# Where the causal mask of the transposed scores is applied: on TensorE before the exponential, or on GpSimd after it

### What is the reference?

```python
def _attend(q, k, v, mask):
    scale = jax.lax.rsqrt(jnp.asarray(D_K, q.dtype))
    logits = jnp.einsum('bhqd,bhkd->bhqk', q, k) * scale
    if mask is not None:
        logits = jnp.where(mask, logits, jnp.asarray(NEG_INF, logits.dtype))
    w = jax.nn.softmax(logits.astype(jnp.float32), axis=-1).astype(q.dtype)
    return jnp.einsum('bhqk,bhkd->bhqd', w, v)
...
qkv = nx @ W_qkv                       # 16 heads of width 8, 2 batches, L = 512
causal = jnp.tril(jnp.ones((L, L), jnp.bool_))[None, None]
ctx = _attend(q, k, v, causal)
```

### Which lines change?

The matmul that adds the triangle to each transposed block goes, and with it the constant `mask_kq`. In its place GpSimd waits for the three exponentials of a head and writes zeros above the diagonal of the four diagonal squares in the arena, by two selects of two 128x128 squares each. The first value product of a group waits for the selects of its four heads instead of for the exponentials. `rstd_of(8)` stands behind the selects of head 22 in GpSimd's list, the later ones behind head 31.

```diff
-            pool.memset(mask_kq[:], 0.0).then_inc(k_rest, 1)
-            pool.wait_ge(k_rest, 3)
+            pool.wait_ge(k_rest, 2)
...
-            pool.affine_select(out=mask_kq[:], in_=mask_kq[:], compare_op=ALU.is_ge, fill=-BIG, base=0,
-                               pattern=[[1, P]], channel_multiplier=-1).then_inc(k_rest, 1)
...
             block_diagonal(kT1, k1bd)
-            rstd_of(8)
+
+            def causal(i, r, g):
+
+                pool.wait_ge(p_exp, 3 * i + 3)
+                for first in (0, N + 384):
+                    step = N if first == 0 else P
+                    tri = pt1[:, r, g, first:first + 2 * step].rearrange("p (a n) -> p a n", a=2)[:, :, 0:P]
+                    pool.affine_select(out=tri, in_=tri, compare_op=ALU.is_ge, fill=0.0, base=0,
+                                       pattern=[[0, 2], [1, P]], channel_multiplier=-1).then_inc(p_mask, 1)
+
+            for i in range(B * H):
+                causal(i, (i // GH) % 2, i % GH)
+                if i == H + 6:
+                    rstd_of(8)
             rstd_of(9)
...
-                    mm(ps[:, bank, at:at + n], k_st[0:ROWS, i * N + k * P:i * N + (k + 1) * P],
-                       q_st[:, i * N + k * P:(i + 1) * N], start=True, stop=False)
-                    t = mm(ps[:, bank, at:at + P], identb[:], mask_kq[:], start=False, stop=True)
+                    t = mm(ps[:, bank, at:at + n], k_st[0:ROWS, i * N + k * P:i * N + (k + 1) * P],
+                           q_st[:, i * N + k * P:(i + 1) * N], start=True, stop=True)
...
                     if k == 0:
-                        pe.wait_ge(p_exp, 3 * GH * (group + 1))
+                        pe.wait_ge(p_mask, 2 * GH * (group + 1))
```

More of the change, by code:

```diff
@@ L90, in build @@
         mask_qk = sb("mask_qk", [P, P], BF16)
-        mask_kq = sb("mask_kq", [P, P], BF16)
         headmask = sb("headmask", [P, H])
@@ L216, in build @@
             ["scores", "exp", "pv", "ox", "T", "rec", "norm"])
+        p_mask = sem("p_mask")
         stored = sem("stored")
@@ L478, in _ @@
             nc.scalar.activation(kT1[:], ps[:, 0, 0:B * M], ACT.Copy).then_inc(c_kv1, 1)
-            act.wait_ge(k_rest, 6)
+            act.wait_ge(k_rest, 4)
             nc.scalar.activation(v1x[:, 0:B * H * VE].rearrange("m (r e) -> m r e", e=VE)[:, :, 0:DH],
@@ L798, in _ @@
             pe.wait_ge(k_ids, 2)
-            pe.wait_ge(k_rest, 6)
+            pe.wait_ge(k_rest, 4)
             def project_q0(b):
```

### What did one profiled run look like?

The page is one execution under the profiler, slowest core; times in us unless marked ns, Lnnn a source line. Parts: engine busy times, 40 slices in busy tenths (PEclk is TensorE's granted clock), DMA queues, the critical chain, the costliest instruction groups (busy, mean ns, idle before and its releaser), DMA issues.

```text
span 523.5 us, 9431 instructions
## 1 busy us (share of the span) xinstructions
PE 369.9 (71%) x3101; PEld 234.9 (45%) x3122; DVE 354.1 (68%) x671; ACT 265.8 (51%) x563; POOL 165.2 (32%) x236
## 2 busy tenths in 40 slices
PE   4427767777677762545658737978999986999686
PEld 2314444445344551334526513434454545676464
DVE  5888999997889959799573659985560207355431
ACT  1258888887678922334221311013468774366522
POOL 4436777776667724133251040000000000000000
PEclk9777899898879755665687958775699999899989
DMA  3400000000000000000000277400000000000001
GB/s 97 151 1 2 2 1 1 0 1 1 2 0 1 1 1 0 1 1 1 0 1 0 70 175 186 91 9 1 1 1 9 1 1 0 1 2 1 2 1 40
DMA packets 8883, 11.26 MB, mean 22 GB/s; under 512 B 729, under 2 KB 8299, under 8 KB 8555
## 3 DMA queue, kind: packets, MB, share of 16 engines
q1 hardware_dynamic: 8833, 10.78, 7.9%
q10 hardware_dynamic: 16, 0.00, 0.0%
HBM read 8.05 MB, written 2.72 MB: 21 GB/s over the span
## 4 chain that ended last, share of the span: by engine, by line
PE 33%; DVE 28%; issue 18%; ACT 12%; POOL 5%; DMA 1%; DVEq 1%; POOLq 0%; ACTq 0%
ACT arena L494 6%; DVE nmax L1204 5%; PE ps L934 4%; DVE xhat L1154 4%; PE ps L1034 4%; PE ps L955 3%; PE ps L970 3%; DVE xmax L1286 3%; DVE nm L1396 3%; PE ps L689 3%; PE ps L899 2%; POOL share L355 2%; DVE qt L1165 2%; DVE xsum L1296 2%; PE ps L715 1%
## 5 line engine op out<-in xcount | busy, mean ns | idle before, releaser
L494 ACT ACTIVATE arena<-ps,nbias,lgs 128x512 f32<-128x512 f32 x128 | 98.3, 772 | 8.2 <-POOL share L355 2.6
L355 POOL TENSOR_SCALAR share<-arena,prec 128x512 f16<-128x512 f32 x128 | 89.7, 701 | 19.8 <-POOL prec L349 11.5
L337 POOL TENSOR_TENSOR rstd<-vareps,neghalf 128x4 f32<-128x4 f32 x12 | 12.2, 1013 | 243.9 <-DVE vareps L1147 243.9
L1204 DVE TENSOR_REDUCE nmax<-ps 128x2 f32<-128x1024 f32 x64 | 77.7, 1215 | 3.7 <-PE ps L769 3.3
L769 PE MATMUL ps<-k_st,qi 128*128 128x512 bf16 x107 | 46.5, 443 | 38.7 <-ACT arena L494 36.8
L1396 DVE TENSOR_REDUCE nm<-ps 128x128 f32 (+3 forms) x128 | 54.3, 483 | 16.3 <-PE ps L936 16.2
L780 PE MATMUL ps<-ident,share 128*128 128x128 f16 x512 | 47.4, 246 | 6.5 <-POOL share L355 6.1
L934 PE MATMUL ps<-k_st,q_st 96*128 96x128 bf16 (+3 forms) x128 | 41.7, 368 | 8.8 <-DVE nm L1396 5.2
L780 PEld LDWEIGHTS ps<-ident,share 128*128 128x128 f16 x512 | 36.5, 111 | 21.9 <-POOL share L355 18.4
L1217 DVE TENSOR_SCALAR share<-ps 128x1024 bf16<-128x1024 f16 x64 | 43.8, 685 | 3.5 <-PE ps L780 2.1
L1286 DVE TENSOR_REDUCE xmax<-ps 128x16 f32<-128x1232 f32 x16 | 22.9, 1433 | 26.2 <-PE ps L1034 22.7
(11 more groups left out here) (165 smaller groups left out, 774.6 us busy)
## 6 DMA issues: line engine op xcount, KB each, us to landing
q_st<-scr_q SPq DMA_DIRECT2D x6, 384.0 KB
k_st<-scr_k SPq DMA_DIRECT2D x6, 384.0 KB
x<-in_x SPq DMA_DIRECT2D x2, 256.0 KB, 3.1
ffw<-in_L_xattn_ff_w SPq DMA_DIRECT2D x1, 512.0 KB, 4.9
w<-in_L_xattn_W SPq DMA_DIRECT2D x2, 256.0 KB, 4.7
out_x<-x SPq DMA_DIRECT2D x2, 256.0 KB, 2.3
scr_q<-share SPq DMA_DIRECT2D x1, 384.0 KB, 2.6
scr_k<-share SPq DMA_DIRECT2D x1, 384.0 KB, 2.9
```

What stands on the lines that cost most here:

```text
L355: w = pool.tensor_scalar(p16[:, r, j, q, :], pexp[:, j, q, :], prec[:, j, q:q + 1], H16, ALU.mult, ALU.add)
L494: nc.scalar.activation(pexp[:, j, q, :], ps[:, 2 * j + q, :], ACT.Exp, bias=nbias[:, j, q:q + 1], scale=lgs[:, 0:1], accum_out=psums[:, j, ...
L1204: nc.vector.tensor_reduce(nmax[:, j, :], ps[:, 2 * j:2 * j + 2, :], AX.X, ALU.max, negate=True)\
```

### How fast was the old version?

| what | value |
|---|---|
| time, median of 3 runs | 521.7 us (516.07 to 524.19) |
| span of the profiled execution | 523.5 us |
| TensorE matmuls busy | 369.9 us, 71% |
| VectorE busy | 354.1 us, 68% |
| ScalarE busy | 265.8 us, 51% |
| GpSimd busy | 165.2 us, 32% |
| share of the chain that ended last: TensorE, VectorE, ScalarE, GpSimd | 33%, 28%, 12%, 5% |
| transposed scores, L955, 128 matmuls | 33.6 us, mean 329 ns |
| mask of the first pass, L936, 128 matmuls | 31.0 us, mean 258 ns |
| exponential of 512 columns, L577, 32 | 19.2 us, mean 599 ns; idle before it 27.4 us, released by L957 |
| reciprocal root, L337, 12 | 12.2 us, mean 1013 ns |

### What was expected?

The prediction took TensorE to set the pace in the second layer's masked self-attention, with ScalarE close behind. Its terms, 9 - 3.5 - 2 - 2, gave about 1.5 us gained: 520 us, range 512 to 529.

### Faster or slower?

Run time went up by 1.0%.

The kernel with the change took 526.25 us against 523.87 us before, medians of 16 runs each; the ratio is 1.010 with a 95% interval of 1.0073 to 1.0127. It is slower, by 1% by the ratio and by 0.5%, 2.4 us, by the medians: the ratio leaves out runs more than 1.5% above the fastest of their kernel, and as those of before reach down to 516.07 us, it drops more of them.

The account below looks back on a forecast made before the run.

Parts of the forecast that it names:

- the gain from the masks: Second layer's masked self-attention: removing 128 mask matmuls at 0.06 us, plus about 1.2 us at half clock, gains at most 9 us.
- the half clock: About five early heads of the masked self-attention run at half clock; their removed masks gain about 1.2 us more.
- the new wait: First value product per four-head group waits for the last head's selects, 0.7 us later in five of eight groups: 3.5 us.
- the reciprocal root: The norm's 1.01 us root, in GpSimd's queue ahead of a group's last head, waits for VectorE: another 2 us lost.
- ScalarE's pace: In the masked self-attention, ScalarE, busy 16.89 of 20 us, swallows a further 2 us of the gain, an estimate.
- The select: GpSimd's two 128x256 fp32 selects per head take 0.3 to 0.6 us each; heads last at least 1.6 us.
- The way to the other side: Slower if selects exceed 0.8 us each or stalls drop TensorE's clock from 1.00 towards 0.50: about 535 us.

### Why was the prediction wrong?

The main cause: the first value product of every group of four heads now waits for GpSimd, and that costs more than the removed mask matmuls had; in one group it waits behind an instruction that has nothing to do with the mask. Taking the mask matmuls away, with no mask at all, gained 0.7% (520.66 against 524.36 us, 3.7 us); having the selects run with nobody waiting for them left that gain whole (520.86 us); making the products wait for them, 526.25 us, turned it into a loss. The wait's price is thus 5.4 us, and 5.0 us where selects and wait were added to the kernel that keeps its mask matmuls (529.39 us). Half of it by the medians, 2.7 us, and 1.1% of 1.8% by the ratios, came from the order of GpSimd's list: with the reciprocal root moved behind the selects of head 23, the last of its group, the kernel took 523.51 us, the same as before.

- **The step that failed: the gain from the masks.** The forecast was 1.5 us gained: 9 us for 128 mask matmuls, less 3.5 us for the new wait, 2 us for the reciprocal root and 2 us that ScalarE's pace would swallow. The first and the last term together said that TensorE's freed time would bring 7 us. The kernel without any mask shows 3.7 us. The two terms between them said 5.5 us, and the runs show 5.4 and 5.0: the price of the wait was about right, and the gain half of what was counted on.
- **Where the gain stayed.** The trace of the kernel without any mask is shorter than before by 2.9 us in the first batch's heads of the causal attention (40.3 against 43.2 us), where the sum's own prices give 5.0 (64 masks at 0.06 us and 1.2 us for the half clock), by 2.1 us in the second batch's (31.6 against 33.7), where 64 masks give 3.8, and longer by 1.3 us after them. In the second batch TensorE's busy time fell by 2.8 us only, and it waited 0.7 us more; in the first the last heads lie beside a trip through memory that ends when it ends. That the gain would be swallowed in part was foreseen, with 2 us for which the prediction names no row. Not foreseen were the 1.3 us lost after the stage: all four kernels without mask matmuls, whatever their selects, took 92.6 to 93.1 us from the first score of the cross-attention to the end, and the two with them 91.3 and 91.4 us.
- **The select and the wait were sized rightly.** 0.3 to 0.6 us was estimated for a select, 0.41 us measured; a head's two take 0.77 us, and GpSimd kept up with the heads. The first product followed the exponential by 0.88 us, just under the 0.9 to 1.3 us foreseen. TensorE idled 0.41 to 0.55 us at ordinary borders between groups, 1.43 us at the last, which has no other head to hide behind. With the root moved out of the way TensorE waited for the selects five times, 3.4 us in all, where five groups and 3.5 us had been foreseen, and these borders still cost what the masks gave: a ratio of 0.999 against 0.993 without any mask.
- **The reciprocal root cost its 2 us, and perhaps the clock's on top.** TensorE idled 2.18 us there, 1.6 us more than at an ordinary border, and soon afterwards ran 3.5 us at half clock: eight value products took 1.51 us instead of 0.85, four transposes 1.12 instead of 0.66, four scores 1.16 instead of 0.72, together 1.6 us. Moving the root gained 2.7 us by the medians. How much of that is the clock's is open: the trace with the root moved has a spell at half clock of its own, which cost 1.7 us, and it is of the slowest of that kernel's ten runs.
- **The way to the other side that was named, selects above 0.8 us or a falling clock giving 535 us, was half of it.** The selects were fast. The clock did fall, but for 3.5 us and not for the stage. That the clock falls because of the stall is not shown: with masks and selects together a stall of 2.00 us was followed by no fall at all in that stage, while with the root moved a wait of 1.43 us was.
- **What the sums leave open.** Of the changed kernel and of each variant there is one trace. The moment at which the clock rose after the first value product of the stage lay 0.9 to 4.2 us after it, 4.2 us in the changed kernel against 2.6 in the kernel before; at half clock the same work takes nearly twice as long (the eight value products above 1.8 times), so this shifts the first stretch by up to some 1.6 us, an estimate, and has to be taken off before stretches are compared. The order of the kernels rests on the medians and intervals, which agree with it. The changed kernel and the variants were timed at different times, each beside the kernel before (523.87 and 524.36 us).

### What carries over to other kernels?

When work moves from a busy engine to an idle one, price the hand-over first: what counts is the time from the last producer to the first consumer, once per wait, and not the idle engine's busy time; here 64 selects were free as long as nobody waited for them, and the waits cost 5.0 to 5.4 us where 128 matmuls had cost 3.7. Read the receiving engine's list from end to end as well, for an engine that was idle may hold one instruction that waits for something else, and from then on everything behind it waits too. Matmuls in the shadow of other matmuls are worth at most the distance between starts, and of that only what no second engine or transfer covers: here 3.7 us of 9. A kernel that leaves them out altogether gives that bound before anything is built.

### What did the runs show of the hardware?

In the four executions without the 128 mask matmuls a later stage, which has the same instructions in all six, was longer than in the two with them. Some 12 to 14 us into the cross-attention TensorE's granted clock falls to half in every kernel, and it stays there longer where the masks are gone. One window each, from 10 us after the first score of the cross-attention to its first value product; before:

```profile
442.10:450.10 8.00, 5.48 (x15) 3.16 (x15) 1.60 (x5) 3.12 (x5) 0.00 (x0) 0.79 0.01 2
```

after:

```profile
441.30:450.60 9.30, 6.79 (x18) 3.65 (x18) 1.58 (x5) 3.10 (x5) 0.00 (x0) 0.63 0.01 2
```

with neither masks nor selects:

```profile
436.10:445.30 9.20, 6.69 (x18) 3.64 (x19) 1.58 (x5) 3.10 (x5) 0.00 (x0) 0.63 0.01 2
```

with both:

```profile
449.10:457.10 8.00, 5.46 (x14) 3.10 (x14) 1.62 (x5) 3.14 (x5) 0.00 (x0) 0.79 0.01 2
```

The stretch takes 8.0 us at a mean clock of 0.79 with the masks and 9.2 to 9.3 us at 0.63 without. VectorE's and ScalarE's busy times agree within 0.04 us in all four, TensorE's rises from 5.5 to 6.7 or 6.8 us. Why the stay at half clock is longer was not tried. The Trainium skill ("TensorE: Matmul & The Clock Gate", Part 1) has a gate with two levels, and says that the point of the transition varies between runs, since it depends on where the gate's own free-running cycle stands. The traces agree as to the levels (0.50 and 1.00 in windows that hold no transition). They show a variation too, 0.9 to 4.2 us after the same instruction over six kernels, which is wider than the half microsecond either way that the Trainium skill gives there. In the cross-attention the moment of the fall differs as well: 13.7 and 14.0 us after its first score with the masks, 11.9 to 12.5 us without. Six executions do not settle whether the masks or the moment make the longer stay.
